# Both score masks of the transposed scores laid by ScalarE, bias and h's high parts moved to GpSimd, one statistics group and the stores moved in their queues

**Profile.** One profiled execution on the slowest core, in us unless ns is written; L12 is line 12 of the kernel. 1 busy time (PEld: TensorE's weight loads), 2 busy tenths in 40 slices (PEclk: granted clock), 3 DMA queues, 4 the chain that ended last, 5 costly groups with the idle time before them and its releaser, 6 DMA issues.

```text
span 731.3 us, 36762 instructions
## 1 busy us (share of the span) xinstructions
PE 693.2 (95%) x15639; PEld 480.1 (66%) x15639; DVE 612.1 (84%) x1483; ACT 581.3 (79%) x1287; POOL 432.6 (59%) x754
## 2 busy tenths in 40 slices
PE   5889999999999999999999999999999999999962
PEld 2457666777666677766666766666776766767651
DVE  3658888888889888988988888988898888888756
ACT  4678888888888888888888787888888888887761
POOL 5425566566656756665675655666575656555446
PEclk9999999999999999999999999999999999999995
DMA  7343654655655456566544556645645564554223
GB/s 190 95 89 78 101 97 93 107 103 104 99 109 109 91 98 103 104 101 106 116 87 81 116 105 90 118 97 86 115 97 111 96 111 89 90 84 67 31 32 58
DMA packets 107779, 70.47 MB, mean 96 GB/s; under 512 B 71840, under 2 KB 105376, under 8 KB 105632
## 3 DMA queue, kind: packets, MB, share of 16 engines
q1 hardware_dynamic: 90752, 51.86, 32.9%
q0 software_dynamic: 16864, 16.26, 18.5%
HBM read 34.54 MB, written 33.03 MB: 92 GB/s over the span
## 4 chain that ended last, share of the span: by engine, by line
PE 91%; ACT 2%; DVE 2%; POOL 2%; issue 2%; DMA 0%; SPq 0%; DVEq 0%; POOLq 0%; ACTq 0%
PE a_ps L352 22%; PE a_ps L364 12%; PE sum_ps L486 12%; PE pv_ps L456 9%; PE sum_ps L459 8%; PE sc_ps L424 7%; PE sc_ps L395 7%; PE a_ps L334 5%; PE sc_ps L373 5%; PE pv_ps L471 2%; PE sc_ps L434 2%; ACT p_sb L596 1%; PE a_ps L486 1%; DVE t_sb L776 1%; DVE smax L718 1%
## 5 line engine op out<-in xcount | busy, mean ns | idle before, releaser
L596 ACT ACTIVATE p_sb<-sc_ps 128x512 f32<-128x512 f32 x256 | 142.8, 603 | 29.2 <-PE sc_ps L434 26.6
L718 DVE TENSOR_REDUCE smax<-sc_ps 128x4 f32<-128x512 f32 x256 | 158.4, 681 | 1.9 <-PE sc_ps L395 1.8
L901 POOL TENSOR_TENSOR oT_lo<-oT,oT_hi 128x256 f16<-128x256 f32 x128 | 85.7, 681 | 91.5 <-ACT oT_hi L609 91.5
L352 PE MATMUL a_ps<-hT,w_hi 128*128 128x512 f16 x512 | 131.7, 380 | 4.2 <-DMA hT<-h_parts 2.7
L456 PE MATMUL pv_ps<-p_sb,v_sb 128*32 128x128 f32 x2048 | 105.0, 276 | 1.1 <-ACT pv_sb L602 1.0
L459 PE MATMUL sum_ps<-p_sb,sel_sum 128*32 128x128 f32 x2048 | 103.8, 273 | 0.0
L588 ACT ACTIVATE sc_ps<-mask_n 128x512 f32<-128x512 bf16 x128 | 76.4, 601 | 31.8 <-DVE smax L718 31.8
L939 POOL DMA_DIRECT2D out<-y_sb x62 | 75.5, 1217 | 42.9 <-DMA out<-in_x 27.2
L706 DVE TENSOR_TENSOR qk_lo<-a_ps,qk_hi 128x512 f16<-128x512 f32 x128 | 86.1, 674 | 17.4 <-ACT qk_hi L577 16.6
L895 POOL TENSOR_TENSOR h_parts<-h_sb,h_parts 128x256 f16<-128x256 f32 x128 | 84.8, 686 | 20.3 <-ACT h_parts L553 17.4
L545 ACT ACTIVATE h_sb<-x_sb,shift,rstd 128x256 f32<-128x256 f32 x128 | 78.3, 614 | 6.6 <-POOL shift L888 6.6
(11 more groups left out here) (116 smaller groups left out, 1679.1 us busy)
## 6 DMA issues: line engine op xcount, KB each, us to landing
x_sb<-in_x SPq DMA_DIRECT2D x124, 128.0 KB
out<-in_x SPq DMA_DIRECT2D x124, 128.0 KB, 2.6
out<-y_sb POOLq DMA_DIRECT2D x62, 256.0 KB, 4.6
w_sb<-in_L_gnn_w_qkv SPq DMA_DIRECT2D x1, 768.0 KB, 7.3
hT<-h_parts SPq DMA_TRANSPOSE x33, 5.4
x_sb<-in_x SPq DMA_DIRECT2D x1, 512.0 KB
out<-t_sb SPq DMA_DIRECT2D x2, 256.0 KB, 2.2
wp_sb<-in_L_gnn_w_proj SPq DMA_DIRECT2D x1, 256.0 KB, 5.2
```

Of the source, the lines that this page charges most:

```text
L352: mm = nc.tensor.matmul(a_ps[c % 2][:].rearrange("p (b n) -> p b n", b=G), w[:, dc, col:col + P], hT[:, par, part, :, dc], start=(k == 0), ...
L596: nc.scalar.activation(p_sb[:, j, i], sc_ps[i][:], ACT.Exp, scale=SCALE).then_inc(p_ready, 1)
L718: nc.vector.tensor_reduce(smax[:, i, 0, j], sc_ps[i][:], AX.X, ALU.max).then_inc(smax_ready, 1)
L901: nc.gpsimd.tensor_tensor(oT_lo[:, b], oT[:, b], oT_hi[:, b], ALU.subtract).then_inc(olo_ready, 1)
```

**Timings so far.**

| what | value |
|---|---|
| time, median of 3 runs | 735.21 us (735.03 to 736.41) |
| profiled execution: its own time, its span | 733.13 us, 731.3 us |
| granted TensorE clock, mean | 0.99 of full speed |
| TensorE matmul busy | 693.2 us, 95% |
| VectorE busy | 612.1 us, 84% |
| ScalarE busy | 581.3 us, 79% |
| GpSimd busy | 432.6 us, 59% |

**Task.**

```python
def reference(x, adj, b, w_qkv, w_proj, b_proj, ln_gamma, ln_beta):   # x: 128 x 128 x 256, adj: 128 x 128
    h = relu(layernorm(x))                    # layer 0, a graph layer with adj as both weights
    A = einsum('od,bdn->bon', adj, h)
    C = A + b[None, :, None]
    x = x + max(relu(A[:, :, None, :] + (C - A)[:, :, :, None]), axis=-1)
    h = relu(layernorm(x))                    # layer 1: attention, 8 heads of 32, masked by adj
    q, k, v = split_heads(h @ w_qkv)
    attn = softmax(where(adj == 0, -inf, q @ k.T * 32 ** -0.5))
    o = (attn @ v).merge_heads() @ w_proj + b_proj
    return x + o + layernorm(o) * ln_gamma + ln_beta
```

**Patch.**

`mask_scores_T` no longer lays a mask while a next step is in flight; ScalarE writes it with the new `lay_second`, one bank after each row maximum, and TensorE waits for all four. ScalarE no longer writes the bias into the output's bank and no longer takes h's high parts after the first step; GpSimd does both, the bias by an addition in SBUF after `take_o`. GpSimd issues the accumulating stores one step later, between h's parts. Small arithmetic on the statistics moves from GpSimd to VectorE, VectorE takes the statistics of the next x ahead of the low part of k's second half, and two clears of `sum_ps` are replaced by a start flag on the first matmul. TensorE takes O3 ahead of V0.

```diff
             def transpose_max(t):
                 pe.wait_ge(smax_twice, t + 1)
-                if t == 1:
-                    pe.wait_ge(max_cleared, 1)
-                elif t > 1:
-                    pe.wait_ge(sum_cleared, t - 1)
                 nc.tensor.matmul(sum_ps[:, 1, :], smax[:].rearrange("p i s j b -> p (i s j b)"), identf[:], is_transpose=True,
                                  start=False, stop=True, skip_group_check=True).then_inc(maxT_psum, 1)
             def mask_scores_T(g, a):
                 if a:
...
+                    pe.wait_ge(laid_second, HC * (g + 1))
                 else:
                     pe.wait_ge(p_ready, UNITS * g + HC)
-                put_mask(mask_k)
+                    put_mask(mask_k)
             def scores_T(g, j):
...
                 for i in range(HC):
                     mm = nc.tensor.matmul(sum_ps[HD * i:HD * (i + 1), 0], sel_sum[:, u], p_sb[:, j, i, b],
-                                          start=False, stop=True, skip_group_check=True)
+                                          start=(u == 0), stop=True, skip_group_check=True)
                 mm.then_inc(pv_psum, 1)
...
             def project_o(g, b):
                 pe.wait_ge(ohi_ready, 2 * g + b // 2 + 1)
                 pe.wait_ge(olo_ready, G * g + b + 1)
-                pe.wait_ge(o_biased, G * g + b + 1)
+                if g >= STEPS - 2:
+                    pe.wait_ge(v_ready, 2 * STEPS)
+                    pe.wait_ge(o_ready, G * g + b - 1)
+                else:
+                    wait(pe, o_ready, G * g + b)
                 if b == 0:
...
                 for k, (o, w) in enumerate(((oT_hi, wp_hi), (oT_hi, wp_lo), (oT_lo, wp_hi))):
                     for j in range(DC):
-                        mm = nc.tensor.matmul(o_ps(g, b), o[:, b, j], w[:, j], start=False, stop=True, skip_group_check=True)
+                        mm = nc.tensor.matmul(o_ps(g, b), o[:, b, j], w[:, j], start=(k == 0 and j == 0), stop=True,
+                                              skip_group_check=True)
                 mm.then_inc(o_psum, 1)
-            ORDER = ("Q0 Y0 Y1 Y2 Y3 E0 Q1 R0 Q2 R1 K0 S0 O0 Q3 L0 O1 N1 E1 O2 L1 V0 O3 K1 S1 P0 P1 P2 P3 V1 "
+            ORDER = ("Q0 Y0 Y1 Y2 Y3 E0 Q1 R0 Q2 R1 K0 S0 O0 Q3 L0 O1 N1 E1 O2 L1 O3 V0 K1 S1 P0 P1 P2 P3 V1 "
...
-            def h_high(t, par, b):
-                act.wait_ge(h_ready, G * t + b + 1)
-                if b == 0:
-                    wait(act, a_psum, 2 * (t - 2))
-                    wait(act, hT_in, 16 * (t - 2))
-                nc.scalar.activation(h_parts[:, par, 0, b], h_sb[:, b], ACT.Copy).then_inc(hhi_ready, 1)
+            def first_high(b):
+                act.wait_ge(h_ready, b + 1)
+                nc.scalar.activation(h_parts[:, 0, 0, b], h_sb[:, b], ACT.Copy).then_inc(hhi_ready, 1)
             def take_masks():
...
                 nc.scalar.activation(o_sb[:, b], o_ps(g, b), ACT.Copy, scale=1.0 / (OS * WS)).then_inc(o_ready, 1)
-            def put_bias(g, b):
-                if b == 0:
-                    act.wait_ge(sum_cleared, g + 1)
-                if g < STEPS - 2:
-                    wait(act, o_ready, G * g + b)
-                else:
-                    act.wait_ge(v_ready, 2 * STEPS)
-                    act.wait_ge(o_ready, G * g + b - 1)
-                nc.scalar.activation(o_ps(g, b), bproj_sb[:], ACT.Copy, scale=OS * WS).then_inc(o_biased, 1)
-            ORDER = ("R0 Q0 R1 H0 R2 Y0 E0 E1 E2 Q1 E3 C0 B0 Q2 H1 R3 O0 H2 H3 B1 C1 Q3 O1 B2 E4 O2 E5 B3 E6 "
-                  "E7 L0 O3 V0 N0 N1 N2 N3 M0 A0 V1").split()
-            FIRST = ("R0 R1 H0 H1 R2 R3 Q0 Q1 H2 H3 Q2 Q3 Z0 Z1 V0 V1 N0 N1 N2 N3 M0 L0").split()
-            LAST = ("Y0 E0 E1 E2 E3 C0 B0 B1 E4 E5 E6 E7 C1 O0 B2 O1 A0 B3 O2 Y0+ O3 B0+ B1+ C0+ C1+ O0+ B2+ "
-                  "O1+ B3+ O2+ O3+").split()
+            def lay_second(g, i):
+                act.wait_ge(smax_ready, UNITS * (g + 1) + i + 1)
+                nc.scalar.activation(sc_ps[i][:], mask_n[:, 1].unsqueeze(1).to_broadcast([P, HC, N]),
+                                     ACT.Copy).then_inc(laid_second, 1)
+            ORDER = ("R0 Q0 R1 R2 Y0 E0 E1 E2 Q1 E3 C0 Q2 R3 C1 O0 J0 J1 J2 J3 Q3 O1 E4 O2 E5 E6 O3 E7 L0 V0 "
+                  "N0 N1 N2 N3 M0 A0 V1").split()
+            FIRST = ("R0 R1 R2 R3 Q0 Q1 Q2 Q3 Z0 Z1 V0 V1 N0 N1 N2 N3 M0 L0").split()
+            LAST = ("Y0 E0 E1 E2 E3 C0 E4 E5 E6 E7 C1 O0 O1 A0 O2 Y0+ O3 C0+ C1+ O0+ O1+ O2+ O3+").split()
...
             def aggregate_x(t):
                 dve.wait_ge(stats1, G * (t + 1))
-                wait(dve, norm1, 4 * t)
+                wait(dve, norm1, 2 * t)
                 for b in range(G):
                     nc.vector.bn_aggr(mv1[:, b], st1[:, b]).then_inc(mv1_ready, 1)
+                dve.wait_ge(mv1_ready, G * (t + 1))
+                nc.vector.tensor_scalar(ve1[:], mv1[:, :, 1], 1.0, EPS, ALU.mult, ALU.add).then_inc(ve1_ready, 1)
+                nc.vector.tensor_scalar(negm1[:], mv1[:, :, 0], -1.0, 0.0, ALU.mult, ALU.add).then_inc(ve1_ready, 1)
             def layer0_max(t, i):
...
                 wait(dve, st_psum, DC * t)
                 nc.vector.scalar_tensor_tensor(crow[:], sum_ps[:, 1, :], -1.0 / MS, cpart[:], ALU.mult,
                                                ALU.subtract).then_inc(clo_ready, 1)
-                if t == 0:
-                    dve.wait_ge(clo_ready, 1)
-                    nc.vector.memset(sum_ps[:, 1, :], 0.0).then_inc(max_cleared, 1)
             def invert_sums(g, part):
...
                 elif part == 1:
                     dve.wait_ge(rsum_ready, g + 1)
                     nc.vector.tensor_copy(rsum16[:], rsum[:]).then_inc(rsum16_ready, 1)
-                    nc.vector.memset(sum_ps[:, 0:2, :], 0.0).then_inc(sum_cleared, 1)
                 else:
                     dve.wait_ge(rsum16_ready, g + 1)
...
                                         ALU.mult).then_inc(oT_ready, 1)
             def stats_o(g, b):
-                dve.wait_ge(o_ready, G * g + b + 1)
+                dve.wait_ge(o_biased, G * g + b + 1)
                 nc.vector.bn_stats(st2[:, b], o_sb[:, b]).then_inc(stats2, 1)
             def aggregate_o(g):
                 dve.wait_ge(stats2, G * (g + 1))
-                wait(dve, norm2, 4 * g)
                 wait(dve, tw_ready, G * g)
                 for b in range(G):
                     nc.vector.bn_aggr(mv2[:, b], st2[:, b]).then_inc(mv2_ready, 1)
+                dve.wait_ge(mv2_ready, G * (g + 1))
+                wait(dve, w2_ready, G * g)
+                wait(dve, y_ready, G * g)
+                nc.vector.tensor_scalar(ve2[:], mv2[:, :, 1], 1.0, EPS, ALU.mult, ALU.add).then_inc(ve2_ready, 1)
+                dve.wait_ge(l0_ready, g + 1)
+                nc.vector.tensor_tensor(base2[:], mv2[:, :, 0], l0[:, g % SLOTS], ALU.add).then_inc(base_ready, 1)
             def finish(g, i):
...
-            ORDER = ("I0 Q0 I1 I2 O0 Q1 O1 Q2 S0 S1 S2 S3 Q3 B0 L0 X0 X1 L1 B1 B2 B3 G0 S4 S5 S6 S7 U0 F0 M0 F1 "
-                  "F2 F3").split()
+            ORDER = ("I0 Q0 I1 I2 O0 Q1 O1 Q2 S0 S1 S2 S3 X0 Q3 B0 L0 X1 L1 B1 B2 B3 G0 S4 S5 S6 S7 U0 F0 M0 "
+                  "F1 F2 F3").split()
...
             def invert_std_x(t, par):
-                pool.wait_ge(mv1_ready, G * (t + 1))
+                pool.wait_ge(ve1_ready, 2 * t + 1)
                 wait(pool, h_ready, G * (t - 2))
-                nc.gpsimd.tensor_scalar(ve1[:], mv1[:, :, 1], 1.0, EPS, ALU.mult, ALU.add).then_inc(norm1, 1)
-                nc.gpsimd.tensor_scalar(negm1[:], mv1[:, :, 0], -1.0, 0.0, ALU.mult, ALU.add).then_inc(norm1, 1)
-                pool.wait_ge(norm1, 4 * t + 1)
                 nc.gpsimd.tensor_tensor(rstd1[:, par], ve1[:], mhalf[:], ALU.pow).then_inc(norm1, 1)
-                pool.wait_ge(norm1, 4 * t + 3)
+                pool.wait_ge(ve1_ready, 2 * t + 2)
+                pool.wait_ge(norm1, 2 * t + 1)
                 nc.gpsimd.tensor_tensor(shift1[:, par], negm1[:], rstd1[:, par], ALU.mult).then_inc(norm1, 1)
+            def h_high(t, par, b):
+                pool.wait_ge(h_ready, G * t + b + 1)
+                if b == 0:
+                    wait(pool, a_psum, 2 * (t - 2))
+                    wait(pool, hT_in, 16 * (t - 2))
+                nc.gpsimd.tensor_copy(h_parts[:, par, 0, b], h_sb[:, b]).then_inc(hhi_ready, 1)
...
                     wait(pool, o_psum, G * g)
                 nc.gpsimd.tensor_tensor(oT_lo[:, b], oT[:, b], oT_hi[:, b], ALU.subtract).then_inc(olo_ready, 1)
+            def bias_o(g, b):
+                pool.wait_ge(o_ready, G * g + b + 1)
+                if g == 0 and b == 0:
+                    pool.wait_ge(c_load, 16 * 5)
+                nc.gpsimd.tensor_tensor(o_sb[:, b], o_sb[:, b], bproj_sb[:], ALU.add).then_inc(o_biased, 1)
             def normalise_o(g):
-                pool.wait_ge(mv2_ready, G * (g + 1))
-                wait(pool, y_ready, G * g)
```

(96 more changed lines are left out.)

**Predicted.** TensorE was taken to bound the kernel: 11.2 us of mask matmuls saved, about 0.2 us a pass (6 to 7 us) left after small waits, less some 1.5 us at the end, giving 730 us, range 724 to 738.

**Outcome.** Change in run time: +1.0%.

The kernel takes 742.55 us after the change (median of 4 runs, 741.3 to 743.72) against 735.12 us before in the same comparison: a ratio of 1.0103, 95% interval 1.0081 to 1.0126. It is slower by 7.4 us. The profiled executions stand further apart, 743.72 us after and 733.13 us before, with spans of 741.9 and 731.3 us.

What follows compares the result with a forecast made beforehand.

Steps and rivals of the forecast that it cites:

- TensorE bounds the steady pass: In the steady passes TensorE runs almost without a gap, so a pass is the sum of its matmuls.
- the mask was on its path: 16 transposed-mask matmuls leave TensorE's chain in 31 of 32 steps, 0.36 us each step, 11.2 us in all.
- the new wait ahead of the second transposed scores: TensorE waiting for ScalarE's last mask write: near zero if ScalarE keeps up, with 0.1 us a pass expected lost.
- GpSimd's second doubt: GpSimd's added work ahead of the output's low part just fills its idle stretch; another small TensorE loss allowed.
- unfavourable case: GpSimd's low part 0.6 us late, TensorE losing 0.25 us net a pass, longer end: 744 us; slower had chance 0.2.
- a pass 0.2 us shorter: Net gain left in each steady pass after the allowed losses: about 0.2 us, 6 to 7 us in all.
- the ends: At the kernel's end, the bias addition and later stores lengthen the closing chain by some 1.5 us.

**Why the prediction was wrong.**

**The main cause.** The change moved h's high parts to GpSimd and put h's low parts at the start of GpSimd's list, where they run at the same time as VectorE operations between SBUF tensors that TensorE waits for. These are `y`, the last step of the output, and behind it `rpair`, the reciprocal softmax sums that TensorE's spread matmuls read. They were held up and ended only behind GpSimd's operation: `rpair` took 0.65 us for 0.27 (0.35 in the changed kernel where nothing lay over it), the slowest `y` 0.90 for 0.48, and TensorE reached the end of the first spread matmuls 0.50 us later in the usual pass. That is more than the 0.36 us that the mask gave back, so the usual pass grew from 21.18 to 21.39 us. With the GpSimd operations of two of the four graphs turned into ones that only write, the kernel took 726.97 us, and with nothing left out and only GpSimd's start delayed 732.28 us, against 742.55 us with the change and 735.1 to 735.4 us without it. In the profiled executions the same thirty passes, from the first `rpair` to the last but one, took 641.3 us before the change, 645.5 with it, 634.5 with GpSimd delayed and 630.1 with the writes only.

The Trainium skill, "SBUF — State Buffer", sections "SBUF: two separate sides" and "Who interferes with whom", says that VectorE and GpSimd share one pair of SBUF ports as an exclusive lock. By it, a VectorE operation with two SBUF inputs meets a GpSimd operation that reads SBUF, and a copy in a two-port mode meets any; whoever starts first keeps the pair for its whole instruction. The traces agree: `rpair`, with its inputs in SBUF, ended 0.15 us behind a GpSimd subtraction; a copy, with a GpSimd clear added to the kernel before that only writes, took 1.23 us for 0.23; and `y`, with two inputs in SBUF, kept its 0.48 us under a clear. Both held operations ended behind GpSimd's by less (0.15 and 0.08 us) than they take alone (0.35 and 0.23 us).

**Right: TensorE bounds the steady pass of the kernel before, and the mask was on its path.** The prediction took 0.36 us a pass for the mask. With the meetings taken away the usual pass is 20.84 to 20.94 us for 21.18 before, 0.24 to 0.34 us less.

**Right: the new wait ahead of the second transposed scores is near zero.** The prediction allowed 0.1 us a pass for TensorE's wait for the mask that ScalarE now lays. In the trace after the change the scores follow the matmuls before them without a gap. Their weight loads waited for ScalarE 31 times, 8.0 us in all, but their matmuls only once, 1.2 us.

**Wrong place: GpSimd's second doubt.** The prediction asked whether GpSimd would be late with the output's low part, which TensorE's output projection needs, and set its unfavourable case, 744 us, on that. The time came out near that figure, but by another way, so that the nearness is luck. The low part began 7.9 us behind the transposed maximum (341.24 - 333.30) for 7.5 before (315.31 - 307.82), and the output's matmuls still followed the scores without a gap. Delaying GpSimd further made the kernel faster.

**The step that failed: TensorE's wait for `rpair`, ahead of the spread matmuls, was put at nothing.** The prediction said that "the work moved among the other engines counts only where it makes TensorE wait". That holds, but it looked at two waits only, for ScalarE's mask and for GpSimd's low part. The third, for `rpair`, was left out, and VectorE's operations were taken to last as long as before. So it forecast a pass 0.2 us shorter, and the usual pass came out 0.21 us longer. TensorE's matmuls waited for `rpair` 23 times, 11.5 us in all, after the change, for twice and 2.9 us before. Two signs stood in the profile before. TensorE's weight load already waited for `rpair`, 25 times and 11.8 us in all; alone this says little, as the waits for ScalarE's mask show. And the longest `t` of VectorE from 100 to 600 us took 0.61 us, where its median was 0.48 us, as for `y` of the same shape: the first pair of `t` (1.02 us for 0.88) ran under GpSimd's operations.

**Too small: the ends.** The prediction had 1.5 us for the closing chain. From the last `rpair` but one to the end the profiled execution grew by 5.2 us (33.1 to 38.2), and its start, up to the first `rpair`, by 1.3 us. Some 1.3 us of the closing growth are a lower TensorE clock: from 705.3 to 709.0 us, behind 0.82 us in which TensorE stood, the granted clock was 0.54 of full speed, near the lower of its two levels. Where GpSimd only wrote, TensorE stood for 0.83 us at the same place, the same matmuls ran at a clock of 1.00, and the closing stretch was still 4.0 us longer than before (37.0 us). From the last emptying of the output's bank to the first normalised scale 6.6 us pass after the change (733.96 - 727.33) for 3.1 before (723.38 - 720.28): both store issues (0.51 and 1.68 us in the chain) now stand ahead of the last normalisation, and the bias additions stand on it with 0.73 us each. No run took these apart.

**What to carry to other kernels.**

Before moving work to GpSimd, mark which VectorE operations take all their operands from SBUF, and which of those another engine waits for; GpSimd's place in time matters there, not only its total. Put GpSimd's operations beside VectorE's work on PSUM, if need be with a wait that makes GpSimd start later; here `oT` and `qk_lo`, which read PSUM, kept their 0.69 and 0.68 us beside GpSimd's subtractions. When an untouched line has a longer mean after a change, look at what runs beside it.

**What was not expected of the hardware.**

The hold lasts until GpSimd's operation ends and is not a slowdown in proportion: a copy of 0.23 us became 1.23 and 1.34 us and ended 0.08 us behind GpSimd's operation of 1.43 and 1.51 us. It goes both ways: GpSimd's own conversion of a high part took 0.39 us at its fastest and 0.64 us where it began under two `t` of VectorE (356.74 us in the kernel after). Others took 0.83 to 0.87 us, but those began under a store issue of GpSimd itself, and how much of that is a hold is not shown. A small operation is hit as hard as a large one: after the change VectorE's `ve`, 128x4 elements, took 0.66 us beside GpSimd's bias addition, while `negm`, of the same size and next in VectorE's list, took 0.16 us with GpSimd at rest.
